# Sparse experts: every product of a block as 64x64 tiles of TensorE

## The edit

All products of a block become tiles of 64 rows by 64 columns, one for each quarter of the array. The inner width is padded to 11 squares of 64 (704) in place of 6 chunks of 114 (684); ten squares take all 256 tokens at a time, two squares side by side in the partitions, and the last is laid out with the block's two halves of 128 tokens side by side. The tokens are turned by eight 64x64 products with the identity, straight into both partition halves, and ScalarE copies them once. The down products write two sums in two banks, each 128x128; ScalarE copies the first, VectorE adds the second, and four 64x64 products turn the sum back. In program order the down products of b-1 now stand between the up parts of b; `turn_x` of b+1 and `turn_back` of b-2 stand behind the third up part, and on ScalarE the copy of the turned tokens stands behind the third silu. The third part is 384 columns wide, the first two are 512. Before, every part was 512 columns wide on 114 partitions.

```diff
-SIZE, CHUNKS = 114, 6
-UP_COLS = SIZE * CHUNKS
-WEIGHT_COLS = UP_COLS + CHUNKS * CH
+SQUARES = 11
+BESIDE = SQUARES // 2
+UP_COLS = SQUARES * CH
+WEIGHT_COLS = UP_COLS + (BESIDE + 1) * CH
+HIDDEN_COLS = BESIDE * BLOCK + P
+PARTS_OF_HIDDEN = ((0, 2 * BLOCK), (2 * BLOCK, 4 * BLOCK), (4 * BLOCK, HIDDEN_COLS))
...
-            PAIRS_C = CHUNKS // 2
+            UPS = len(PARTS_OF_HIDDEN)
             up_ps = [[psi(f"up_ps{w}{i}") for i in (0, 1)] for w in (0, 1)]
-            x_ps, out_ps = psi("x_ps"), psi("out_ps")
             y_ps = [psi(f"y_ps{i}") for i in (0, 1)]
+            turn_ps = inner.enter_context(nc.psum_tensor(f"{name}_turned_ps", [P, 2, 512], F32))
             xin = sbi("xin", [P, HELD, SUB, ROW])
             turned = sbi("turned", [P, 2, BLOCK])
             silu = sbi("silu", [P, 2, 2 * BLOCK])
-            hidden = sbi("hidden", [P, 2, PAIRS_C, 2 * BLOCK])
-            y_half = sbi("y_half", [P, 2, BLOCK])
+            hidden = sbi("hidden", [P, 2, HIDDEN_COLS])
+            y_half = sbi("y_half", [P, 2, P])
             yout = sbi("yout", [P, HELD, SUB, CH])
...
                 def turn_x(b):
                     pe.wait_ge(x_loaded[b % HELD], 16 * (b // HELD + 1))
+                    if b >= 4:
+                        pe.wait_ge(y_ready, b - 3)
                     for j in range(SUB):
-                        last = nc.tensor.transpose(x_ps[0:CH, j * P:(j + 1) * P], xin[:, b % HELD, j, 0:CH],
-                                                   k.ident[:, :])
+                        for t, tokens in enumerate(halves_of):
+                            for copy in halves_of:
+                                last = nc.tensor.matmul(turn_ps[copy, t, j * CH:(j + 1) * CH], xin[tokens, b % HELD, j, 0:CH],
+                                                        k.ident[tokens, tokens], start=True, stop=True)
                     last.then_inc(x_turned, 1)
 
                 def up(b, c):
-                    n = PAIRS_C * b + c
+                    n = UPS * b + c
                     if n >= 2:
                         pe.wait_ge(hidden_done, n - 1)
-                    for chunk in (2 * c, 2 * c + 1):
-                        for w in (0, 1):
-                            rows_of = slice(w * CH, (w + 1) * CH)
-                            last = nc.tensor.matmul(up_ps[w][n % 2][0:SIZE,
-                                                                    chunk % 2 * BLOCK:(chunk % 2 + 1) * BLOCK],
-                                                    weights[rows_of, b % WEIGHTS, chunk * SIZE:(chunk + 1) * SIZE],
-                                                    turned[rows_of, b % 2, :], start=True, stop=True)
+                    first, end = PARTS_OF_HIDDEN[c]
+                    for at in range(first, end, BLOCK):
+                        for w, inputs in enumerate(halves_of):
+                            for side, out in enumerate(halves_of):
+                                whole = at < BESIDE * BLOCK
+                                square = at // BLOCK * 2 + side if whole else SQUARES - 1
+                                tokens = slice(0, BLOCK) if whole else slice(side * P, (side + 1) * P)
+                                width = BLOCK if whole else P
+                                last = nc.tensor.matmul(up_ps[w][n % 2][out, at - first:at - first + width],
+                                                        weights[inputs, b % WEIGHTS, square * CH:(square + 1) * CH],
+                                                        turned[inputs, b % 2, tokens], start=True, stop=True)
                     last.then_inc(up_done, 1)
 
-                def downs(b):
-                    pe.wait_ge(hidden_done, PAIRS_C * (b + 1))
-                    for c in range(CHUNKS):
-                        half = c % 2
-                        col = UP_COLS + c * CH
-                        last = nc.tensor.matmul(y_ps[b % 2][half * CH:(half + 1) * CH, 0:BLOCK],
-                                                weights[0:SIZE, b % WEIGHTS, col:col + CH],
-                                                hidden[0:SIZE, b % 2, c // 2, c % 2 * BLOCK:(c % 2 + 1) * BLOCK],
-                                                start=(c < 2), stop=(c >= CHUNKS - 2))
-                    last.then_inc(down_done, 1)
-
-                def fold(b):
+                def downs(b, first, end):
+                    if first == 0 and b >= 1:
+                        pe.wait_ge(y_kept, b)
+                    for s in range(first, end):
+                        if s % 2 == 0:
+                            pe.wait_ge(hidden_done, UPS * b + s // 2 + 1)
+                        col = UP_COLS + s * CH
+                        for r, inputs in enumerate(halves_of):
+                            for j, out in enumerate(halves_of):
+                                at = s * BLOCK + j * P
+                                nc.tensor.matmul(y_ps[r][out, 0:P], weights[inputs, b % WEIGHTS, col:col + CH],
+                                                 hidden[inputs, b % 2, at:at + P], start=(s == 0),
+                                                 stop=(s == BESIDE - 1 and r != j))
+                    if end == BESIDE:
+                        col, at = UP_COLS + BESIDE * CH, BESIDE * BLOCK
+                        for r, rows in enumerate(halves_of):
+                            last = nc.tensor.matmul(y_ps[r][rows, 0:P], weights[rows, b % WEIGHTS, col:col + CH],
+                                                    hidden[rows, b % 2, at:at + P], start=False, stop=True)
+                        last.then_inc(down_done, 1)
+
+                def turn_back(b):
                     pe.wait_ge(y_kept, b + 1)
-                    if b > 0:
+                    if b >= 1:
                         pe.wait_ge(y_ready, b)
-                    for j in range(SUB):
-                        last = nc.tensor.matmul(out_ps[:, j * CH:(j + 1) * CH],
-                                                y_half[:, b % 2, j * P:(j + 1) * P], k.fold[:, :],
-                                                start=True, stop=True)
-                    last.then_inc(folded, 1)
+                    for j, inputs in enumerate(halves_of):
+                        for t, tokens in enumerate(halves_of):
+                            last = nc.tensor.matmul(turn_ps[tokens, j, OUT], y_half[inputs, b % 2, tokens],
+                                                    k.ident[inputs, inputs], start=True, stop=True)
+                    last.then_inc(turned_back, 1)
 
                 turn_x(0)
                 for b in range(SLOT_BLOCKS):
                     pe.wait_ge(x_copied, b + 1)
                     pe.wait_ge(w_loaded[b % WEIGHTS], 16 * (b // WEIGHTS + 1))
                     up(b, 0)
+                    if b >= 1:
+                        downs(b - 1, 0, 2)
                     up(b, 1)
+                    if b >= 1:
+                        downs(b - 1, 2, BESIDE)
+                    up(b, 2)
                     if b + 1 < SLOT_BLOCKS:
                         turn_x(b + 1)
                     if b >= 2:
-                        fold(b - 2)
-                    up(b, 2)
-                    if b >= 1:
-                        downs(b - 1)
-                downs(SLOT_BLOCKS - 1)
-                fold(SLOT_BLOCKS - 2)
-                fold(SLOT_BLOCKS - 1)
+                        turn_back(b - 2)
+                downs(SLOT_BLOCKS - 1, 0, BESIDE)
+                turn_back(SLOT_BLOCKS - 2)
+                turn_back(SLOT_BLOCKS - 1)
 
             @block.scalar
             def _(act):
                 def copy_x(b):
                     act.wait_ge(x_turned, b + 1)
-                    nc.scalar.copy(turned[0:CH, b % 2, :], x_ps[0:CH, 0:BLOCK])
-                    nc.scalar.copy(turned[CH:P, b % 2, :], x_ps[0:CH, 0:BLOCK]).then_inc(x_copied, 1)
+                    if b >= 3:
+                        act.wait_ge(turned_back, b - 2)
+                    nc.scalar.copy(turned[:, b % 2, :].rearrange("p (j t i) -> p t j i", j=SUB, t=2),
+                                   turn_ps[:, :, 0:P].rearrange("p t (j i) -> p t j i", j=SUB))\
+                        .then_inc(x_copied, 1)
+
+                def keep_first(b):
+                    act.wait_ge(down_done, b + 1)
+                    if b >= 2:
+                        act.wait_ge(turned_back, b - 1)
+                    nc.scalar.copy(y_half[:, b % 2, :], y_ps[0][:, 0:P]).then_inc(y_first, 1)
 
                 copy_x(0)
                 for b in range(SLOT_BLOCKS):
-                    for c in range(PAIRS_C):
-                        n = PAIRS_C * b + c
+                    for c, (first, end) in enumerate(PARTS_OF_HIDDEN):
+                        n = UPS * b + c
+                        if c == 2 and b >= 1:
+                            keep_first(b - 1)
                         act.wait_ge(up_done, n + 1)
                         if n >= 2:
                             act.wait_ge(hidden_done, n - 1)
```

(54 more changed lines are left out.)

## The computation

```python
B, T, C, E, H = (8, 512, 64, 8, 682)
...
'w1': ... (E, H, C),  'w2': ... (E, C, H),  'w3': ... (E, H, C)
# for each token x and each of its TOP_K = 2 experts e, added up with the router's gates g:
#   y = g * ( w2[e] @ ( silu(w1[e] @ x) * (w3[e] @ x) ) )
```

## Where the time went without the edit

| what | value |
|---|---|
| median of the runs | 2269.88 us |
| span of the profiled execution | 2264.3 us |
| TensorE busy | 1680.2 us (74%) |
| VectorE busy | 1236.9 us (55%) |
| ScalarE busy | 965.4 us (43%) |
| GpSimd busy | 593.7 us (26%) |
| DMA engines, mean of 16, 1300 to 1600 us | 0.43 to 0.50 busy |
| TensorE busy, 1300 to 1600 us and 1900 to 2200 us | 299.96 of 300 us in each, granted clock 1.00 |

### Its profile

How to read it: one execution, slowest core, us unless ns; L and a number is a source line. 1 busy time by engine, 2 the same in 40 slices (tenths; PEclk the granted TensorE clock), 3 DMA queues, 4 the chain that set the end, 5 groups by cost and what they waited for, 6 DMA issues and landing times. The chain is left out here.

```text
span 2264.3 us, 30176 instructions
## 1 busy us (share of the span) xinstructions
PE 1680.2 (74%) x11029; PEld 971.8 (43%) x11029; DVE 1236.9 (55%) x2402; ACT 965.4 (43%) x1715; POOL 593.7 (26%) x591
## 2 busy tenths in 40 slices
PE   2899996897999982301213599999937439999994
PEld 2533333346333342100003366666626436666663
DVE  6553335756533347587877565555552456555554
ACT  2465553432656543336123344444413324444441
POOL 0100000001000000000003777743344077776332
PEclk8699996996999985555555799999968759999997
DMA  1222220001222210000000355444367124444444
GB/s 41 67 69 65 66 66 21 0 1 29 76 69 70 64 39 0 0 0 0 0 0 22 110 148 147 147 138 133 112 150 151 27 76 138 145 149 144 134 133 149
DMA packets 117300, 175.30 MB, mean 77 GB/s; under 512 B 38074, under 2 KB 66490, under 8 KB 116642
## 3 DMA queue, kind: packets, MB, share of 16 engines
q1 hardware_dynamic: 99874, 155.39, 24.0%
q0 software_dynamic: 17280, 17.99, 2.4%
HBM read 148.60 MB, written 24.70 MB: 77 GB/s over the span
## 5 line engine op out<-in xcount | busy, mean ns | idle before, releaser
L1359 DVE TENSOR_TENSOR ffn_hidden<-ffn_silu,ffn_up_ps 114x512 f32<-114x512 f32 x426 | 292.7, 687 | 339.4 <-ACT ffn_silu L1327 338.2
L1269 PE MATMUL ffn_up_ps<-ffn_turned,ffn_weights 64*114 64x256 f32 x3408 | 445.2, 394 | 4.2 <-DMA ffn_weights<-in_ffn_weights 2.2
L1327 ACT ACTIVATE ffn_silu<-ffn_up_ps 114x512 f32<-114x512 f32 x426 | 254.4, 597 | 387.4 <-PE ffn_up_ps L1269 385.4
L736 ACT ACTIVATE ffn_hidden<-ffn_up_ps,ffn_b 128x512 f32<-128x512 f32 x512 | 310.1, 689 | 198.2 <-PE ffn_up_ps L631 198.1
L879 POOL DMA_INDIRECT slots<-ffn_rows,ffn_slot x256 | 254.5, 994 | 531.9 <-DVE ffn_slot L992 385.6
L1248 POOL DMA_INDIRECT results<-ffn_yout,ffn_xin x284 | 272.1, 958 | 244.6 <-DVE ffn_yout L1345 179.0
L1269 PEld LDWEIGHTS ffn_up_ps<-ffn_turned,ffn_weights 64*114 64x114 f32 x3408 | 287.5, 175 | 109.2 <-issue 55.9
L631 PE MATMUL ffn_up_ps<-ffn_T,ffn_up_w 64*128 64x512 f32 x1024 | 262.7, 626 | 2.5 <-ACT ffn_hidden L736 2.5
L652 PE MATMUL ffn_y_ps<-ffn_hidden,ffn_down 128*64 128x512 f32 x1024 | 247.8, 605 | 3.6 <-DVE ffn_y_total L526 3.6
L1280 PE MATMUL ffn_y_ps<-ffn_hidden,ffn_weights 114*64 114x256 f32 x1704 | 215.2, 388 | 0.0
L526 DVE SCALAR_TENSOR_TENSOR ffn_gated<-ffn_y_ps,ffn_b,ffn_gates 128x512 f32<-128x512 f32 x96 | 72.0, 750 | 204.7 <-PE ffn_y_ps L652 203.2
(11 more groups left out here) (413 smaller groups left out, 2120.7 us busy)
## 6 DMA issues: line engine op xcount, KB each, us to landing
ffn_weights<-in_ffn_weights SPq DMA_DIRECT2D x142, 534.0 KB
ffn_gates<-gate_rows SPq DMA_DIRECT2D x128, 256.0 KB
ffn_xin<-slots SPq DMA_DIRECT2D x142, 66.0 KB
sht_mix<-in_sht_weights SPq DMA_DIRECT2D x8, 1024.0 KB, 7.8
results<-ffn_yout,ffn_xin POOLq DMA_INDIRECT x284, 2.4
slots<-ffn_rows,ffn_slot POOLq DMA_INDIRECT x256
D<-results SPq DMA_DIRECT2D x16, 256.0 KB, 5.5
ffn_second<-results SPq DMA_DIRECT2D x16, 256.0 KB, 6.3
```

The costliest lines, as they stand in the source:

```text
L736: nc.scalar.activation(hidden[:, n % 2 * UNITS + j, :], up_ps[j][:, :], ACT.Gelu, bias=b1[:, bias_at:bias_at + 1], scale=1.0).then_inc(hid ...
L1269: last = nc.tensor.matmul(up_ps[w][n % 2][0:SIZE, chunk % 2 * BLOCK:(chunk % 2 + 1) * BLOCK], weights[rows_of, b % WEIGHTS, chunk * SIZE:( ...
L1327: nc.scalar.activation(silu[0:SIZE, n % 2, :], up_ps[0][n % 2][0:SIZE, :], ACT.Silu).then_inc(silu_done, 1)
L1359: nc.vector.tensor_tensor(hidden[0:SIZE, b % 2, c, :], silu[0:SIZE, n % 2, :], up_ps[1][n % 2][0:SIZE, :], ALU.mult).then_inc(hidden_done, 1)
```

## On the chip

New time over old: 0.9847, so faster.

The changed kernel takes 2232.53 us (median of 4 runs, 2231.02 to 2236.49) against 2269.29 us before in the same comparison: ratio 0.9847, 95% interval 0.9825 to 0.9868, so faster by 1.5% or about 37 us. Forecast were 2287 us, slower, with 2250 to 2340 as the range; both the direction and the range were missed.

A forecast was written before the change was run, and what follows sets the result against it. TensorE was taken to bound both loops over blocks; 3.7 + 1.37 + 0.2 = 5.27 us a block, 0.12 more than before, times 142 blocks, 17 us slower: 2287 us, range 2250 to 2340.

The forecast's parts named there:

- the loops are bound by TensorE: Both loops over blocks: TensorE is busy all the time, 5.15 us a block; ScalarE, VectorE and GpSimd have slack.
- the stream of the new tiles: A block's products on four tiles together: up 2.4 us in 5.5 rounds, down 1.3 us, together 3.7 us.
- the starts of groups fall away: Between groups of products: with one shape everywhere the start goes, 0.18 us more than streaming for eight records.
- the end of a block becomes a wait for ScalarE: Block's end: next block's turning and copy stand last, so the next block waits for a chain on ScalarE.
- the price of this chain: Block's end: silu starts after 0.30 us, takes 0.48, copy 0.36, TensorE resumes after 0.21; 1.37 us with handover.
- a wait of nearly 1 us: Block's end: what remains of the 1.37 us after turning products fill about 0.4; new in each block.
- The 0.21 for the resumption: Start of the next block: TensorE resumes 0.21 us after ScalarE's copy.
- the 0.2 us for many short records: Streams of a block: about 2 ns more on each of 92 records, 0.2 us.
- the rival in which each load delays its own tile's stream: Each tile's weight load delays its stream: 5.6 us a block, 2335 us; no chance of its own, slower overall 0.56.
- +0.12: Forecast change of a whole block: 5.27 us, 0.12 more than before, over 142 blocks 17 us slower.
- a way to the other side: Short records cost nothing and silu starts sooner: 5.0 us a block, kernel 2250 us; faster overall had chance 0.32.

## Afterwards

### Why the forecast was wrong: two costs too large, beside an estimate of the stream that held

The kernel became 37 us faster, 2269.3 to 2232.5 us, though it was forecast 17 us slower. The main cause is that TensorE, which bounded the loops over blocks, no longer changes the shape of its tiles within a block. Each change costs 0.14 to 0.20 us in the traces. This was shown by putting 64x128 tiles back for the up products of the changed kernel, with the same sums: with five changes of shape in a block the time rose from 2232.5 to 2358.6 us (ratios to the kernel before 0.9847 and 1.0415), and with the same records ordered so that three are left it was 2310.2 us. That is 48 us for two changes in each of 142 blocks, 0.17 us each.

The balance of a block, from the two timelines (us):

| part of TensorE's block | before | after | difference |
|---|---|---|---|
| streams of the up and down products | 3.92 | 3.70 | -0.22 |
| starts of groups of another shape | 0.50 | 0 | -0.50 |
| turning in and back | 0.73 | 0.56 | -0.17 |
| wait for ScalarE's copy | 0 | 0.55 | +0.55 |
| block | 5.15 | 4.81 | -0.34 |

The streams before are 24 up and 12 down records at 109 ns; those after are 92 up and down records, from 1422.17 us to about 1425.87, with the last one starting at 1425.82. Four tiles have 5.5 rounds of up products in place of six, which is the 0.22.

Before, the starts are what a group takes from its start to the next group's beyond its stream: 1426.99 - 1425.07 - 1.74 = 0.18 us for the 16 up records, 0.18 for the 8 of the third part, 0.14 for the 12 down records. The turning is what is left, from 1426.99 to 1427.72 us, and holds two more changes of shape (128x64, 128x128, 64x114):

```profile
1426.99 0.41 PE L1258 MATMUL ffn_x_ps<-ident,ffn_xin 128*64 128x128 f32 x2
...
1427.23 0.56 PE L1291 MATMUL ffn_out_ps<-fold,ffn_y_half 128*128 128x64 f32 x4
```

After, the wait is the idle time that the profile gives, and the turning the rest. The split between these two hangs on the modelled end of the last product: with the turning moved ahead, the block took 4.17 us, so 0.64 of the two together is wait.

Point by point.

- That the loops are bound by TensorE was right, and so was the stream of the new tiles: 3.7 us expected, 3.7 measured.
- That the starts of groups fall away was right, and it is the largest gain. The Trainium skill ("TensorEngine Tiling (Array Packing)", Key Properties) says that a change of the tiling mode drains TensorE; this case agrees, with 0.17 us for each. How much of this is the emptying of the array and how much the first weight loads, which at a change start with the products and not ahead of them, no run separates.
- That the end of a block becomes a wait for ScalarE was right: the turning of the next block stands last and its copy behind the third silu. With that order alone, on the old tiles, the kernel took 2362.1 us; with the turning moved ahead in the changed kernel, 2169.8 us. So the wait gives back 0.55 (0.64 by this run) of the 0.89 us that a block gains otherwise.
- The first term that failed is the price of this chain, 1.37 us from the end of the streams to the next block's start. It measures 1.11 us: 0.28 until the silu starts, 0.41 from its start to the copy's, 0.37 for the copy, 0.05 to resume. The forecast had 0.30, 0.48, 0.36 and 0.21, and 0.02 for handover; less 0.4 for the turning products it made a wait of nearly 1 us, which is 0.55 to 0.64. The silu was counted at its full length, but the copy starts before the silu's record ends, in the kernel before too. The 0.21 for the resumption was taken from one of the first blocks of the loop, from the copy's end at 1279.96 us to 1280.17. There the first up part waits for VectorE's product of the part two before as well, and this one ended later than the copy, at 1280.06 us (its line stands below). On the old tiles with the late order TensorE resumes 0.06 us after the copy.
- The second is the 0.2 us for many short records, carried over from a product on four strips at 15.8 ns a record against 13.6. That reading divided the length of the whole group, 1.99 us, which holds the 0.22 us of its last record; from start to start the same 126 records take 14.2 ns each. Here records of 128 columns take 27 ns and those of 256 take 54, half of what they take with two tiles, so the term is nil. The four tiles do not hold each other up, nor do their weight loads, so the rival in which each load delays its own tile's stream, 2335 us, is out. The Trainium skill ("TensorE: Matmul & The Clock Gate", Step-by-step: what each phase is for) says that weight loads are pulled ahead of running products, into a background buffer for one. This trace agrees: the loads of the down products start 0.22 us ahead of the first of them, while the up products run, and the 27 ns a record include all loads.
- Together these are 0.26 + 0.20 = 0.46 us a block, which turns +0.12 into -0.34. The forecast had named a way to the other side, short records that cost nothing and a silu that starts sooner, 5.0 us a block and 2250 us; the kernel went further, since the resumption was priced too high as well.

VectorE's product that ends behind the copy, in the kernel before (start, length; the copy is the second of two, 1279.60 us and 0.36 long):

```profile
1279.37 0.69 DVE L1359 TENSOR_TENSOR ffn_hidden<-ffn_silu,ffn_up_ps 114x512 f32<-114x512 f32 x1 [0.65 <-ACT ffn_silu L1327]
```

Of 142 x 0.34 = 48 us only about 37 arrive. In the traces 140 periods of the loops, from a block's first silu to the next block's, save 35 us and not 47. Some 1.5 us of the rest are the first two periods of each stage, and two long periods near the end of the second stage's scatter take 2 us. The remainder, 8.5 us, is in 54 blocks that take 4.84 to 5.22 us while GpSimd issues its transfers without a pause (0.76 of the time busy between 1300 and 1400 us, 0.40 between 1500 and 1600, where every block takes 4.81). In most of these the copy starts 0.44 to 0.67 us after the silu rather than 0.41, although the turning products had ended (here 0.64):

```profile
1313.20 0.30 PE L1316 MATMUL ffn_turned_ps<-ident,ffn_y_half 64*64 64x64 f32 x6
1313.22 0.49 ACT L1364 ACTIVATE ffn_silu<-ffn_up_ps 128x384 f32<-128x384 f32 x1 [0.41 <-PE ffn_up_ps L1285]
...
1313.86 0.37 ACT L1345 COPY ffn_turned<-ffn_turned_ps 128x256 f32<-128x256 f32 x1
1314.28 1.09 PE L1285 MATMUL ffn_up_ps<-ffn_turned,ffn_weights 64*64 64x256 f32 x16 [0.78 <-ACT ffn_turned L1345]
```

What holds the copy was not tried and stays open; only the coincidence with GpSimd's dense stretch is shown.

### What to carry to other kernels

Where TensorE alternates between products of different tile shapes, count the changes of shape: at 0.17 us each, five in each of 142 blocks made the changed kernel 126 us slower. Where the shapes must differ, group the products by shape. When an engine's last work of an iteration feeds the first of the next through another engine, move it ahead of work that does not depend on it; here this is worth about another 60 us, until the scattered tokens arrive too late. Take latencies for a forecast from the steady stretch and from start to start, and see in it whether one record begins before the last has ended, and whether the engine waited for something else too.

### What the runs showed of the hardware

Four 64x64 tiles, one for each quarter of the array, ran fully together in fp32: 54 ns a record of 256 columns and 27 ns one of 128, at granted clock 1.00 (2.4 GHz), against 109 ns of 256 columns with two tiles. Two tiles of 64x128 gave the same work in the same streaming time, so what the smaller tiles bring here is the common shape; that the up products take 5.5 rounds in place of six brings 0.22 us of a block. While the shape stayed, weight loads started 0.22 us ahead of the next group's first product; at the five changes of shape in a block with 64x128 up tiles they started together with it. With a wait of 0.55 us in each block of 4.81 the granted clock stayed at 1.00 from 1300 to 1600 us.
